# Attention, two buffers for transposed probabilities: transposing a pair ahead of the value matmuls of the pair before it

## The edit

In each stage TensorE's stream now holds the transposes of pair hp - 1 before the value matmuls of pair hp - 2, and so just before the output product of hp - 2 come those value matmuls. PT is doubled: the pair's parity chooses the buffer. The second buffer lies in a free part of the same arena. The streams of ScalarE and GpSimd are unchanged, and VectorE's changes only in the address of the copies. The end of the last batch keeps its order.

```diff
-        PT = [ARENA[:, 3584 + 384 * i:3968 + 384 * i] for i in range(2)]
+        PT = [[ARENA[:, o + 384 * i:o + 384 * (i + 1)] for i in range(2)] for o in (3584, 4608)]
...
-                    probs = PT[h][:, 0:N] if k == 0 else PT[h][:, N:N + T]
+                    probs = PT[hp % 2][h][:, 0:N] if k == 0 else PT[hp % 2][h][:, N:N + T]
...
+                if hp >= 1:
+                    pe_transpose_probs(pe, b, hp - 1)
+                elif not first:
+                    pe_transpose_probs(pe, b - 1, PAIRS - 1)
                 if hp >= 2:
                     pe_values(pe, b, hp - 2)
                 elif hp == 1 and not first:
                     pe_values(pe, b - 1, PAIRS - 1)
-                if hp >= 1:
-                    pe_transpose_probs(pe, b, hp - 1)
-                elif not first:
-                    pe_transpose_probs(pe, b - 1, PAIRS - 1)
                 if hp == 2:
                     pe_uniform(pe, b)
                 if hp >= 2:
...
-                dve.tensor_copy(PT[h][:, :], bT[h][:, 0:3 * T]).then_inc(s(done), 1)
+                dve.tensor_copy(PT[hp % 2][h][:, :], bT[h][:, 0:3 * T]).then_inc(s(done), 1)
```

## The computation

```python
b, n, h, d = 8, 256, 16, 64
qh, kh, vh = heads(layernorm(x) @ Wq), heads(ctx @ Wk), heads(ctx @ Wv)
dots = einsum('bhid,bhjd->bhij', qh, kh) * d ** -0.5
dots = where(mask | causal, -max, dots)
attn = softmax(dots, axis=-1)
out = einsum('bhij,bhjd->bhid', attn, vh)
x = x + tanh(g_xattn[0]) * (out.reshape(b, n, h * d) @ Wo + bo)
```

## Baseline

| | before |
|---|---|
| time, median of 3 | 770.84 us (767.83 to 771.04) |
| span of the profiled execution | 765.9 us |
| TensorE matmul busy | 695.8 us (91%) |
| VectorE busy | 527.0 us (69%) |
| ScalarE busy | 340.8 us (45%) |
| GpSimd busy | 212.1 us (28%) |

### Profiler output for the unedited kernel

How to read it: one execution, slowest core, us unless ns; L and a number is a source line. 1 busy time by engine, 2 the same in 40 slices (tenths; PEclk the granted TensorE clock), 3 DMA queues, 4 the chain that set the end, 5 groups by cost and what they waited for, 6 DMA issues and landing times. The chain is left out here.

```text
span 765.9 us, 14975 instructions
## 1 busy us (share of the span) xinstructions
PE 695.8 (91%) x4617; PEld 587.5 (77%) x4617; DVE 527.0 (69%) x1945; ACT 340.8 (45%) x962; POOL 212.1 (28%) x380
## 2 busy tenths in 40 slices
PE   5779999898989899979999999978898798999997
PEld 5667878787878787758888888866665587888886
DVE  4677777777777777765776767579844687566665
ACT  3556666666666666643233333246533222223221
POOL 1244434343434343520111113003454333000000
PEclk9999999999999999989999999989999799999999
DMA  7500000000000000000000001010000000000000
GB/s 223 151 1 22 2 21 0 21 1 19 0 20 5 15 12 4 15 1 0 15 15 1 28 0 42 1 56 1 0 2 1 0 1 1 15 1 14 0 15 15
DMA packets 17181, 14.49 MB, mean 19 GB/s; under 512 B 1593, under 2 KB 14449, under 8 KB 17137
## 3 DMA queue, kind: packets, MB, share of 16 engines
q1 hardware_dynamic: 14592, 12.62, 5.5%
q10 hardware_dynamic: 2544, 1.31, 0.7%
HBM read 12.88 MB, written 1.05 MB: 18 GB/s over the span
## 5 line engine op out<-in xcount | busy, mean ns | idle before, releaser
L391 ACT ACTIVATE ARENA<-ARENA,NEGM 128x128 f32<-128x128 f32 (+1 forms) x256 | 114.1, 447 | 102.0 <-DVE NEGM L470 102.0
L510 POOL TENSOR_SCALAR ARENA<-ARENA,RCP 128x128 f32<-128x128 f32 (+1 forms) x256 | 106.6, 435 | 187.0 <-DVE RCP L492 187.0
L800 PEld LDWEIGHTS bank<-W2S,ARENA 128*128 128x128 f32 x1024 | 124.1, 193 | 4.9
L800 PE MATMUL bank<-W2S,ARENA 128*128 128x128 f32 x1024 | 125.6, 276 | 0.0
L754 DVE SCALAR_TENSOR_TENSOR ARENA<-bank,WSL,ARENA 128x128 f32<-128x128 f32 x240 | 67.5, 344 | 50.2 <-PE bank L800 50.0
L785 PE MATMUL bank<-XTHI,SPLITS 128*128 128x512 f32 (+1 forms) x256 | 92.0, 422 | 8.1 <-DVE ARENA L702 8.1
L858 ACT ACTIVATE ARENA<-bank,COLS 128x512 f32<-128x512 f32 x64 | 44.0, 688 | 95.9 <-PE bank L785 95.7
L858 ACT ACTIVATE ARENA<-bank 128x512 f32<-128x512 f32 x64 | 38.3, 598 | 108.5 <-PE bank L785 107.4
L470 DVE CUSTOM_DVE_ANT_0 ARENA<-bank,MB 128x128 f32<-128x128 f32 (+1 forms) x256 | 76.2, 350 | 9.4 <-PE bank L263 7.7
L785 PEld LDWEIGHTS bank<-XTHI,SPLITS 128*128 128x128 f32 x256 | 51.1, 200 | 19.1 <-DVE ARENA L702 8.7
L404 DVE COPY ARENA<-bank 128x384 f32<-128x384 f32 x128 | 63.6, 539 | 1.1 <-PE bank L276 1.1
(11 more groups left out here) (180 smaller groups left out, 1293.6 us busy)
## 6 DMA issues: line engine op xcount, KB each, us to landing
W1RAW<-in_L_ffn_W SPq DMA_DIRECT2D x8, 256.0 KB, 2.6
X<-in_x ACTq DMA_DIRECT2D x4, 256.0 KB, 11.3
CS<-in_ctx SPq DMA_DIRECT2D x8, 128.0 KB, 2.1
W1RAW<-in_L_ffn_w_gate SPq DMA_DIRECT2D x8, 128.0 KB, 2.1
W1RAW<-in_L_ffn_w_up SPq DMA_DIRECT2D x8, 128.0 KB, 2.2
out_x<-X SPq DMA_DIRECT2D x4, 256.0 KB, 2.3
RAW<-in_L_xattn_Wq SPq DMA_DIRECT2D x1, 512.0 KB, 5.6
RAW<-in_L_xattn_Wk SPq DMA_DIRECT2D x1, 512.0 KB, 6.5
```

The source lines that it names most:

```text
L391: act.activation(SP[k][:, c:c + w], SP[k][:, c:c + w], ACT.Exp, bias=NEGM[k][:, i:i + 1], scale=-1.0, accum_out=RSUM[k][:, i:i + 1]).then_ ...
L510: last = pool.tensor_scalar(SP[k][:, c:c + w], SP[k][:, c:c + w], RCP[k][:, i:i + 1], 1.0, ALU.mult, ALU.mult)
L800: l = pe.matmul(P[4 + e % 2][:, t * D:(t + 1) * D], HT[e % 2][:, j, t * T:(t + 1) * T], W2S[m][:, (2 * e + j) * D:(2 * e + j + 1) * D], st ...
```

## Measured

The kernel now needs 4.6% more time.

The changed kernel takes 804.6 us in the median of four runs (803.95 to 805.73), against 770.3 us, the median of four of the kernel before: a ratio of 1.0461 (95% interval 1.0436 to 1.0487), so about 34 us slower.

What follows compares the result with a forecast made beforehand. It took TensorE and ScalarE's in-order queue as equally tight, in one cycle with VectorE and GpSimd per pair of heads. 64 us less 6 gave 770.8 + 58 = 829 us, range 800 to 846.

Steps and rivals of the forecast that it cites:

- Slower, and by this path: Attention: a later eviction delays exponentials, reciprocal, normalisation, transposes and the next eviction, not absorbed by the next pair; chance 0.94.
- Nothing to gain from earlier transposes: VectorE's copies of the transposed had no idle time before them, so moving about 0.8 us of transposes earlier gains nothing.
- Plus 1.2 us in a stage without the value projection: Pair without value projection: eviction starts near 209.78 instead of 208.59, exponentials and reciprocal follow as before; plus 1.2 us.
- Plus 0.8 us in a stage with it: Pair with value projection: values move from 203.58 to 204.4, eviction from 204.56 to 205.35; plus 0.8 us.
- The mean of 1.0 us over 64 pairs, less 6 us: All attention pairs: mean loss 1.0 us over 64 pairs, 64 us, less 6 us for slack.
- The allowance of 6 us: Taken off the 64 us for the first two pairs and the changes of batch, where some slack was seen.
- The other sum, 805 us from the bare wait for the eviction: If each pair exposes only the bare eviction, 0.1 + 0.36 + 0.07 us, the time is 805 us; no chance given.

## Review

### Why the prediction was right, and which of its terms was mis-sized

The main cause, outright: the transposes ahead of the value matmuls close a ring between neighbouring stages. ScalarE's eviction of the value result stands in its queue ahead of one or two exponentials; these release the reciprocal, it releases GpSimd's normalisation, that releases the transposes; and since TensorE works in order, the value matmuls, which don't need these transposes at all, now wait behind them, and the next eviction behind the value matmuls. One turn is 0.34 + 1.68 + 0.80 + 0.92 + 0.28 + 1.12 = 5.14 us, and six neighbouring kinds of stage that had taken 4.04 to 4.81 us took 5.14 to 5.48. With the eviction put behind the last exponential and the output product behind the next scores, in the same new order of transposes and values, the kernel took 764.3 us, 0.9948 of before; with the product moved and the eviction left in its place it took 815.9 us. So the loss hangs on the eviction's place between the exponentials. (The eviction moved without the product was not tried, nor were the two moves in the old order, so the 764.3 us don't say what the new order of transposes and values is worth by itself.)

Step by step:

- **Slower, and by this path: right.** The prediction said that ScalarE's queue is as tight as TensorE, that the transposes took away the cover of the eviction, that a later eviction delays the exponentials, the reciprocal and the normalisation, and that this closes on itself. The 5.14 us turn and the runs above show it. ScalarE keeps its order: in one stage of the changed kernel's trace the row maxima of the exponential behind the eviction were written by 210.62, but it began at 212.46, 0.28 us after the eviction's start at 212.18, for which ScalarE had stood idle for 1.06 us. This agrees with the Trainium skill, in "TensorE: Matmul & The Clock Gate", section "Architectural detail: the array is 16× 32×32, not 1× 128×128", which calls ScalarE's queue strictly first in, first out.
- **Nothing to gain from earlier transposes: right.** VectorE's copies of the transposed probabilities had no idle time ahead of them before, and have none now. The second buffer alone took 768.56 us beside 768.58.
- **Plus 1.2 us in a stage without the value projection: nearly right.** The kind of stage that it was read from, the seventh of a batch, went from 4.04 to 5.14 us, plus 1.1.
- **Plus 0.8 us in a stage with it: too large.** The kind of stage that it was read from, the sixth, went from 4.59 to 5.14 us, plus 0.55. The prediction shifted the value matmuls by the transposes' length from where they had started, 2.24 us after the reciprocal. But the transposes start when GpSimd allows it, 2.02 us after the reciprocal, which gives back 0.2 us.
- **The mean of 1.0 us over 64 pairs, less 6 us: the term that was mis-sized.** From the first reciprocal to the last the way grew from 299.4 to 336.5 us, 37.1 us, or 0.59 us for each of the 63 distances. A ring has one length for all stages, so a stage that it holds loses 5.14 us less what it took before, and the prediction put the increments of two sampled stages on all. Those two lost 0.83 us on average, not 1.0. The other four inner stages, 1 to 4 counted from 0, lost 0.67, 0.88, 0.34 and 0.79 us, stage 7 about 0.5, and the stage at the change of batch nothing: it takes 6.2 us before and after. That is 4.8 us for a batch, 34 us for seven. In the first batch, where three stages took 5.7 to 6.1 us already and lost nothing, it is another 3.4. The allowance of 6 us for all this had to be 27 by the traces, 30 by the medians. The prediction had the slack in hand and didn't use it: it read 4.82 us as the mean of 34 pairs and 4.3 us for the two sampled ones, 0.52 us more, which over 64 pairs is 33 us and not 6. Taken off 64, that leaves 31. Hence 829 us forecast and 804.6 measured, inside the range. (The profiled executions, from which the 37.1 us come, lie 37.3 us apart, the medians 34.3.)
- **The other sum, 805 us from the bare wait for the eviction (0.53 us in each of 64 pairs), hit the number by luck.** Taking that wait off TensorE, with the product moved behind the next scores, left stages 2 to 6 at 5.14 us and the kernel at 815.9 us. A sum that fits is no evidence of its cause.
- **Where the ring's length comes from.** With half of GpSimd's normalisation left out, the changed kernel took 782.7 us, 22 us less, and the kernel before 766.1 us beside 767.9. The normalisation was off the path and is on it now. The order still costs about 16.5 us between these two, and the traces show a second limit close under the ring, TensorE's own order with its wait for the eviction inside: with it a stage without the value projection took 4.42 us, and one with it stayed at 5.14.

### What to carry to other kernels

Before two pieces of work are swapped in an in-order queue, follow what the one that comes later releases until the way returns to the swapped place: if it comes round within one stage, its length is the new least stage, whatever the engines' shares of busy time say. Price it as that length less each stage's own time before, stage by stage over one whole batch, not from one or two of them. Look for the next limit too: shortening the ring by 0.8 us gave 0.72 us in a stage without the value projection, and nothing in the sixth stage, which has it. An eviction that sits between the exponentials ties ScalarE to TensorE's order; behind the last of them, with its consumer one stage later, it left the same transposes-first order at 764 us.

### What was unexpected of the hardware

In the changed kernel with the output product moved behind the next scores, TensorE stood idle 2.0 us at each of six changes of batch, and at four of them the granted clock then fell to the lower level (1.2 GHz of 2.4) for 3 to 7 us. Timeline and stretches of a change where it fell; the stretches give busy time by engine, and the granted clock third from the end:

```profile
152.12 0.55 PE L316 MATMUL bank<-ident,CS 128*128 128x128 f32 x2 [2.02 <-DVE XN L444]
```

```profile
150.00:152.00 2.00, 0.09 (x1) 0.00 (x0) 2.00 (x6) 0.00 (x0) 1.81 (x5) 1.00 0.08 28
152.00:156.00 4.00, 3.73 (x18) 2.63 (x18) 2.01 (x10) 2.07 (x8) 0.48 (x1) 0.57 0.11 33
```

and of one where it didn't, behind a wait just as long:

```profile
196.97 0.43 PE L316 MATMUL bank<-ident,CS 128*128 128x128 f32 x2 [2.02 <-DVE XN L444]
```

```profile
197.00:199.00 2.00, 2.00 (x18) 1.52 (x18) 1.47 (x8) 1.83 (x7) 0.34 (x1) 1.00 0.04 14
```

The stages behind the four falls took 6.75, 6.96, 6.33 and 6.63 us, and the one after the third of them 7.89, where 5.34 and 6.25 us stood without a fall: (6.75 + 6.96 + 6.33 + 6.63 - 4 x 5.34) + (7.89 - 6.25) = 7 us together. The changed kernel waits at most 1.5 us there, and its granted clock stayed at the full level from 36 us to the end of attention. The level is the one that the Trainium skill names for an array little used of late ("TensorE: Matmul & The Clock Gate", section "What's actually happening"); why two of six equal waits of 2.0 us were not followed by it stays open.
